# A graph layer with a mixture-of-experts layer on one core: ScalarE's order, the opening, the filling rows and the last batch rearranged

**Trace summary.** How to read it: one execution, slowest core, us unless ns; L and a number is a source line. 1 busy time by engine, 2 the same in 40 slices (tenths; PEclk the granted TensorE clock), 3 DMA queues, 4 the chain that set the end, 5 groups by cost and what they waited for, 6 DMA issues and landing times.

```text
span 1343.9 us, 24311 instructions
## 1 busy us (share of the span) xinstructions
PE 1243.0 (92%) x6928; PEld 712.1 (53%) x6928; DVE 1090.5 (81%) x2094; ACT 964.9 (72%) x1032; POOL 979.3 (73%) x806
## 2 busy tenths in 40 slices
PE   0899999989998999899989999998999996999994
PEld 0345454444444544454445444544455476999994
DVE  7879897979797979798979897989797855456875
ACT  1886979597859786978697869786878753455552
POOL 1678687888788868886888788778877856566665
PEclk9999999989998999899999999999999999999997
DMA  9634242434243424332433333334225332335664
GB/s 260 163 100 123 74 108 73 126 80 110 69 127 80 110 69 127 83 105 78 120 100 88 96 102 104 94 87 111 79 66 173 90 94 82 98 95 167 191 170 142
DMA packets 179007, 148.27 MB, mean 110 GB/s; under 512 B 85080, under 2 KB 157152, under 8 KB 178912
## 3 DMA queue, kind: packets, MB, share of 16 engines
q1 hardware_dynamic: 145376, 91.56, 25.4%
q0 software_dynamic: 25088, 51.50, 14.1%
q10 hardware_dynamic: 8448, 4.20, 1.1%
HBM read 97.80 MB, written 32.59 MB: 97 GB/s over the span
## 4 chain that ended last, share of the span: by engine, by line
PE 62%; DVE 14%; issue 11%; ACT 4%; POOL 3%; DMA 3%; SPq 2%; DVEq 1%; ACTq 0%; POOLq 0%
PE slot L1237 44%; PE slot L1336 9%; PE rk_ps L1345 4%; DVE onehot L840 4%; DVE agg L850 2%; POOL dispatched L541 2%; ACT xs L616 2%; POOL near L530 1%; PE slot L1320 1%; ACT pay L646 1%; SPq L392 1%; PE fin_ps L1273 1%; DMA xin<-in_x 1%; PE fin_ps L1267 1%; DVE stats L810 1%
## 5 line engine op out<-in xcount | busy, mean ns | idle before, releaser
L1237 PE MATMUL slot<-onehot,xparts 128*128 128x512 f16 x4352 | 967.3, 383 | 39.4 <-DVE onehot L840 38.4
L530 POOL DMA_INDIRECT near<-feat,nb_row x512 | 656.9, 1283 | 225.4 <-issue 152.4
L1237 PEld LDWEIGHTS slot<-onehot,xparts 128*128 128x128 f16 x4352 | 428.9, 99 | 545.1 <-issue 57.1
L602 ACT ACTIVATE onehot<-onehot,one 128x2048 f16<-128x2048 f16 x192 | 372.6, 1988 | 0.0
L850 DVE TENSOR_TENSOR agg<-slot,agg 128x512 f32<-128x512 f32 x256 | 174.9, 683 | 96.5 <-PE slot L1237 91.9
L594 ACT ACTIVATE onehot<-rank_t,slot_bias 128x2048 f16<-128x2048 f16 x96 | 186.7, 1992 | 79.8 <-PE slot L1237 79.7
L594 ACT ACTIVATE onehot<-shared,slot_bias 128x2048 f16<-128x2048 f16 x96 | 186.6, 1991 | 72.9 <-PE slot L1237 62.9
L541 POOL DMA_INDIRECT dispatched<-pay,pos_i x128 | 172.5, 1348 | 49.1 <-issue 37.8
L578 POOL DMA_INDIRECT pair_rows<-onehot x144 | 144.9, 1006 | 76.7 <-issue 60.3
L1336 PE MATMUL slot<-onehot,xs 128*128 128x128 f32 x1152 | 155.9, 279 | 7.6 <-DVE xs L1065 6.6
L756 DVE TENSOR_TENSOR_SCAN shared<-shared 128x1024 f16<-128x1024 f16 x64 | 146.7, 2292 | 2.2
(11 more groups left out here) (147 smaller groups left out, 791.9 us busy)
## 6 DMA issues: line engine op xcount, KB each, us to landing
adj_in<-in_adj SPq DMA_DIRECT2D x64, 512.0 KB, 4.7
onehot<-dispatched SPq DMA_DIRECT2D x144, 64.5 KB, 1.9
near<-feat,nb_row POOLq DMA_INDIRECT x512, 2.5
near<-pair_rows SPq DMA_DIRECT2D x16, 512.0 KB
xin<-in_x SPq DMA_DIRECT2D x8, 512.0 KB
feat<-fill SPq DMA_DIRECT2D x4, 1024.0 KB
feat<-xs SPq DMA_DIRECT2D x8, 512.0 KB, 6.4
shared<-in_L_ffn_w SPq DMA_DIRECT2D x2, 2048.0 KB
```

Of the source, the lines that this page charges most:

```text
L530: pool.indirect_dma_start(out=near[:, i, c, :], out_offset=None, in_=feat[:, :], in_offset=bass.IndirectOffsetOnAxis(ap=nb_row[:, h, i, c: ...
L602: last = act.activation(part, part, ACT.Relu, bias=one[:, 0:1], scale=-1.0)
L1237: last = pe.matmul(bank[r][:, :], xparts[:, h, j, part_, :], onehot[:, r, j * CH:(j + 1) * CH], start=(j == 0 and part_ == 0), stop=(j == ...
```

**Starting point.**

| what | before |
|---|---|
| time, median of 3 | 1342.49 us (1341.07 to 1343.22) |
| the profiled execution | 1345.65 us, span 1343.9 us, mean granted TensorE clock 0.978 |
| busy PE / DVE / ACT / POOL | 92% / 81% / 72% / 73% |
| opening: VectorE starts its last rank (L761) | 18.94 us |
| opening: SyncE issues the stores that fill `feat` (L392) | 5.70 us, for 12.68 us |
| opening: four transposes (L373) issued | 24.50 to 33.76 us |
| opening: first slot product (L1237) / first gather (L530) | 38.45 us / 42.58 us |
| the last gathered load of pairs is issued (L450) | 1332.85 us, its data used from 1336.79 us |

**Reference program.**

```python
# x (8, 1024, 128) f32, adj (8, 1024, 1024) int32 with about 3% ones; 16 experts, hidden 256, top 2
def gnn(A, X, W, b):                       # X is layernorm(x)
    mask = A != 0
    vals, idx = top_k(where(mask, -arange(N), -inf), 25)     # the first 25 neighbours
    feats = where(valid, X[idx], -inf)
    agg = feats.max(axis=2)
    agg = where(degree <= 25, maximum(agg, 0.0), agg)
    return relu(concatenate([X, agg], -1) @ W + b)

def ffn(x, gate_w, gate_b, w1, w2, w3):    # x is layernorm(x)
    top_probs, top_idx = top_k(softmax(x @ gate_w + gate_b), 2)     # then divided by their sum
    # each token goes to its two experts: (silu(x @ w1[e]) * (x @ w2[e])) @ w3[e], weighted and summed

x = x + gnn(adj, layernorm(x), W, b)
x = x + ffn(layernorm(x), ...)
```

**Patch.**

- In the slot loop ScalarE takes the two square roots (`root1`, `root2`) after the one-hot work of their slot, no longer before; the payload rows of the chunk behind move from slot 12 to 11 in second halves, `apply1` from 11 to 12, `hi_part` from 12 to 13; VectorE's `ln1_scale` and `lo_part` move one slot later.
- `feat` holds two batches in turn and no longer eight, so a quarter as many rows are filled at the start, and a store to it waits until the gathers from the old rows are reduced. Small weights are loaded through ScalarE's queue. In the opening layernorm is done between the ranks, the features are stored between the second and third transpose, the adjacency loads come after the transposes, VectorE builds all of the first three one-hots, and finds the first neighbours after them. The first chunk reduces its gathered rows later (slots 8, 11, 13, 16).
- The filling rows are stored right after the routing of the next-to-last half batch, 640 rows for each expert and no longer 128, before the rows of tile 16 are loaded; the scatter of the last half batch waits for them and overwrites. The steps of the last half batch come one to three tiles earlier.
- The last batch is loaded, combined and stored in 8 single tiles on two DMA queues (SyncE's and ScalarE's), no longer in two groups of four, and the last exponential follows the last expert result.

```diff
-    REDUCED = (4, 9, 12, 15)
+    REDUCED, FIRST_REDUCED = (4, 9, 12, 15), (8, 11, 13, 16)
     MERGE_AT, GNN_AT = 3, 6
-    ROOT2_AT, SCALE2_AT, PAY_AT, X2_AT, LOGIT_AT, LOGITS_AT = 7, (8, 10), (9, 12), (10, 13), (12, 15), (12, 16)
-    LN1_AT, ROOT1_AT, SCALE1_AT, XS_AT, HI_AT, LO_AT = 8, 9, 10, 11, 12, 14
+    ROOT2_AT, SCALE2_AT, PAY_AT, X2_AT, LOGIT_AT, LOGITS_AT = 7, (8, 10), (9, 11), (10, 13), (12, 15), (12, 16)
+    LN1_AT, ROOT1_AT, SCALE1_AT, XS_AT, HI_AT, LO_AT = 8, 9, 11, 12, (12, 13), 15
...
+    TAIL_ROWS = CH + P
...
-    feat = nc.dram_tensor("feat", (B * FEAT, C), f32).ap()
+    feat = nc.dram_tensor("feat", (2 * FEAT, C), f32).ap()
...
-        NEAR_AT, MERGED_AT, PRODUCT_AT, X1_AT, STATS_AT, VAR_AT, RSTD_AT, APPLY_AT = 0, 0, 1, 2, 3, 4, 5, 6
-        TURN_AT, LOGITP_AT, LOGITD_AT, PICK_AT, RANKP_AT, RANKD_AT, SEND_AT, MAP_AT = 8, 9, 10, (11, 12), 14, 15, 15, 17
+        NEAR_AT, MERGED_AT, PRODUCT_AT, X1_AT, STATS_AT, VAR_AT, RSTD_AT, APPLY_AT = 0, 0, 1, 1, 2, 3, 4, 4
+        TURN_AT, LOGITP_AT, LOGITD_AT, PICK_AT, RANKP_AT, RANKD_AT, SEND_AT, MAP_AT = 6, 7, 8, (9, 10), 12, 12, 12, 14
...
+        def load_last(eng, tiles):
+
+            eng.wait_ge(s_res, QT * (2 * B - 4))
+            for u in range(UN):
+                eng.wait_ge(s_yst[u], 16 * (B + 1))
+            for i in tiles:
+                eng.dma_start(pairs_in[:, 2 * (B - 1) % GB + i // QT, i % QT, :],
+                              pair_rows[2 * (LAST + i) * P:2 * (LAST + i + 1) * P, :].rearrange("(p c) d -> p (c d)", c=2))\
+                    .then_inc(s_tail[i], 16)
+
+        def store_last(eng, i):
+
+            eng.wait_ge(s_res, LAST + i + 1)
+            eng.dma_start(out_rows[(LAST + i) * P:(LAST + i + 1) * P, :], res[:, 2 * (B - 1) % GB + i // QT, i % QT, :])\
+                .then_inc(s_tail_out, 16)
...
+                if not isinstance(b, int):
+                    sp.wait_ge(s_red, 2 * CT * (b - 1) + 1)
+                    sp.nop(nofuse=True)
+                sp.dma_start(feat[ds((b % 2) * FEAT, N), :].rearrange("(t p) c -> p t c", p=P), xs[:, :, :])\
...
-            sp.dma_start(w_gnn[:, :, :], W.rearrange("(k p) o -> p k o", p=P)).then_inc(s_w, 16)
-            sp.dma_start(bias_bc[:, :], bias.rearrange("(a o) -> a o", a=1).broadcast_to([P, C])).then_inc(s_w, 16)
-            sp.dma_start(gw[:, :], gate_w).then_inc(s_w, 16)
-            sp.dma_start(gb_bc[:, :], gate_b.rearrange("(a o) -> a o", a=1).broadcast_to([P, NE])).then_inc(s_w, 16)
             sp.wait_ge(s_const, N_CONST)
 
-            for i in range(B * N // FILL):
-                sp.dma_start(feat[i * FILL:(i + 1) * FILL, :].rearrange("(e p) c -> p e c", p=P),
-                             fill[:, :, 0:C]).then_inc(s_absent, 16)
-            sp.dma_start(feat[B * N:B * FEAT, :], fill[0:B, 0, 0:C]).then_inc(s_absent, 16)
-            sp.wait_ge(s_absent, 16 * (B * N // FILL + 1))
+            sp.dma_start(feat[0:FILL, :].rearrange("(e p) c -> p e c", p=P), fill[:, :, 0:C]).then_inc(s_absent, 16)
             for i in range(CT):
                 turn(0, 0, i)
+                if i == 1:
+                    sp.wait_ge(s_absent, 32)
+                    store_features(0)
+            for i in range(CT):
                 load_adj(1, i)
-            store_features(0)
...
-                    row = sp.value_load(cnt_fill[0:1, e:e + 1], min_val=0, max_val=NE * REGION - P)
-                    sp.dma_start(dispatched[ds(row, P), :], fill[:, e, :]).then_inc(s_filled, 16)
+                    row = sp.value_load(cnt_fill[0:1, e:e + 1], min_val=0, max_val=NE * REGION - TAIL_ROWS)
+                    sp.dma_start(dispatched[ds(row, TAIL_ROWS), :].rearrange("(i p) c -> p i c", p=P),
+                                 fill[:, e:e + 1, :].broadcast_to([P, TAIL_ROWS // P, PW])).then_inc(s_filled, 16)
...
+            sp.wait_ge(s_filled_at, 1)
+            sp.wait_ge(s_numbered, 1)
+            fill_up()
             for j in range(UN, PAIR_TILES):
-                if j == FILL_AT:
-                    sp.wait_ge(s_filled_at, 1)
-                    sp.wait_ge(s_numbered, 1)
-                    fill_up()
                 if j == SAFE:
-                    sp.wait_ge(s_filled, NE * 16)
                     sp.wait_ge(s_scat, 2 * TILES * 16)
                     sp.wait_ge(s_fill, 16)
                     sp.wait_ge(s_red, CT * NCHUNK)
...
                         load_pairs(q)
 
 
-            for b in range(B - 2, B):
-                for u in range(UN):
-                    sp.wait_ge(s_yst[u], 16 * (b + 2))
-                for q in range(2 * b, 2 * b + 2):
-                    load_pairs(q)
+            for u in range(UN):
+                sp.wait_ge(s_yst[u], 16 * B)
+            for q in range(2 * B - 4, 2 * B - 2):
+                load_pairs(q)
+            load_last(sp, range(0, NB, 2))
+            for i in range(1, NB, 2):
+                store_last(sp, i)
...
+                    pool.wait_ge(s_filled, NE * 16)
...
-                    if fin and s == ROOT2_AT:
-                        root2(k - 1)
                     if fin and s == PAY_AT[h if prep else 0]:
                         apply2(k - 1, 1 - h)
                     if fin and s == X2_AT[h if prep else 0]:
                         evac_x2(k - 1)
                     if not prep and s == SHARE_AT:
                         shares(0, TILES - NB, B - 1)
-                    if prep and h and s == ROOT1_AT:
-                        root1(b + 1)
                     if prep and h and s == XS_AT:
                         apply1(k + 1, b + 1)
-                    if prep and h and s == HI_AT:
+                    if prep and h and s == HI_AT[1]:
                         hi_part(k + 1, b + 1)
-                    if prep and not h and s == HI_AT:
+                    if prep and not h and s == HI_AT[0]:
                         second_chunk(k + 1)
                     for step, ahead in ((finish_onehot, s + AHEAD), (distances, s + AHEAD + 1)):
                         if ahead in ACT_SLOTS:
                             step(k, h, ahead)
                         elif prep and ahead - S in ACT_SLOTS:
                             step(k + 1, 1 - h, ahead - S)
-
+                    if fin and s == ROOT2_AT:
+                        root2(k - 1)
+                    if prep and h and s == ROOT1_AT:
+                        root1(b + 1)
+
+            act.dma_start(w_gnn[:, :, :], W.rearrange("(k p) o -> p k o", p=P)).then_inc(s_w, 16)
+            act.dma_start(bias_bc[:, :], bias.rearrange("(a o) -> a o", a=1).broadcast_to([P, C])).then_inc(s_w, 16)
+            act.dma_start(gw[:, :], gate_w).then_inc(s_w, 16)
+            act.dma_start(gb_bc[:, :], gate_b.rearrange("(a o) -> a o", a=1).broadcast_to([P, NE])).then_inc(s_w, 16)
+            act.wait_ge(s_const, N_CONST)
+            act.dma_start(feat[FILL:2 * FEAT, :], fill[0:2 * FEAT - FILL, 0, 0:C]).then_inc(s_absent, 16)
             root1(0)
             apply1(0, 0)
             hi_part(0, 0)
-            act.wait_ge(s_const, N_CONST)
-            for s in range(AHEAD + 1):
-                if s in ACT_SLOTS:
-                    distances(0, 0, s)
-                    if s < AHEAD:
-                        finish_onehot(0, 0, s)
+            act.sem_inc(s_dist, 2)
+            act.wait_ge(s_oha, 1)
...
+            evac_y(PAIR_TILES - 1)
             shares(TILES - NB, TILES, B + 1)
-            evac_y(PAIR_TILES - 1)
-            for q in range(QUADS - 4, QUADS):
+            for q in range(QUADS - 4, QUADS - 2):
                 store_result(q)
+            load_last(act, range(1, NB, 2))
+            for i in range(0, NB, 2):
+                store_last(act, i)
...
+            def first_act_onehot():
+
+                wait(dve, s_slot, ACT_SLOTS[0] - reused_after(0, ACT_SLOTS[0]) + 1)
+                dve.tensor_scalar(onehot[:, ring(0, ACT_SLOTS[0]), :], rank_t[0], float(SG + ACT_SLOTS[0] + 1), None, ALU.is_equal)\
+                    .then_inc(s_oha, 1)
...
-                    dve.tensor_copy(cnt_fill[:, :], taken[:, B + 1, :]).then_inc(s_filled_at, 1)
...
+                    reduced = FIRST_REDUCED if isinstance(k, int) and k == 0 else REDUCED
+                    if s in reduced:
+                        near_reduce(k, b, h, reduced.index(s))
...
+                            dve.tensor_copy(cnt_fill[:, :], taken[:, B, :]).then_inc(s_filled_at, 1)
...
+                if i == 0:
+                    ln1_stats(0, 0)
+                if i == 1:
+                    ln1_scale(0)
+            lo_part(0)
+            for s in range(AHEAD):
+                if s == ACT_SLOTS[0]:
+                    first_act_onehot()
+                make_onehot(0, 0, s)
             dve.wait_ge(s_const, N_CONST)
             for i in range(CT):
                 find_members(0, i)
             dve.wait_ge(s_fe, 1)
             neighbour_rows(0, 0)
-            lo_part(0)
-            for s in range(AHEAD):
-                make_onehot(0, 0, s)
```

(63 more changed lines are left out.)

**Outcome.** The kernel now needs 2.6% less time.

The changed kernel takes 1308.84 us (median; 1307.39 to 1310.28), the kernel before 1342.86 us in the same series: a ratio of 0.9743, 95% interval 0.9718 to 0.9768, or 34.0 us less. The forecast was 1289 us with a range of 1271 to 1308, so the time ended 20 us above it and just outside the range.

What follows compares the result with a forecast made beforehand. The prediction took TensorE to bound the kernel, with GpSimd's gathers limiting the slot loop's gain. Its terms, 9 + 29 + 12 + 3 = 53 us off 1342.5 us, gave 1289 us, range 1271 to 1308.

Steps and rivals of the forecast that it cites:

- one of four terms: Whole kernel: savings of 9 us in the opening, 29 in the slot loop, 12 in the expert part, 3 in the tail.
- The opening: Kernel start: transposes no longer queue behind the table's filling; first product at 28 to 30 us, 9 us earlier.
- The slot loop: Slot loop: TensorE's payload waits and lower clock go, 41 us at most; GpSimd's gathers bind first, so 29 us.
- the 17 us set for it: Slot loop: the clock's drops to its lower level after payload waits cost about 17 us more over the loop.
- the 12 us that the prediction set aside: Slot loop: savings of 41 us at most were taken as only 29 us, because GpSimd is nearly full.
- The expert part: Expert part: larger filling stores, some 18 us, just fit ahead of tile 16; saves 10 us and 2 us of clock.
- The old stall: Expert part, kernel before: TensorE's 10.3 us wait for rows stood behind 12 us of filling stores on SyncE.
- its extreme: Slower case, about 1350 us: GpSimd stalls every batch 4 us more and filling rows hold tile 16 by 20 us; slower 0.03.
- The tail: Kernel end: last loads land in pieces and the last exponential no longer precedes the last result; saves 3 us.

**Why the prediction was wrong: one of four terms went the other way.**

**The main cause of the outcome.** The kernel became 34.0 us faster (1342.86 to 1308.84 us) above all because in the slot loop ScalarE writes the payload rows before it does the next batch's layernorm. With the order of the slot loop alone put back (ScalarE's square roots, payload and layernorm, and two VectorE steps that moved with them), the kernel took 1335.27 us, TensorE waited 28.2 us for the payload where the changed kernel waits 2.8 us, and the slot loop took 1047.8 us for 1018.4 us. Which of the moved steps counts most was not separated. The rest of the gain is the opening: with that order put back, 9.3 us remained.

**The opening: right in its total, with some luck.** The step was that the transposes no longer stand behind the filling of the feature table, so that the first product starts at 28 to 30 us, 9 us earlier. It starts at 28.0 us for 38.45 us. Two parts of the sum were off and nearly cancelled. The last rank ended at 23.4 us and not near 22 us, and a transpose took 3 to 4 us to land and not the 6 us assumed. The start is set by the ranks, by way of one transpose and one one-hot.

**The slot loop: right in mechanism and in its total.** The step was that 24 us of waits and up to 17 us of lower clock go, but that GpSimd's instructions, 4.4 us a batch short of filling it, bind first and leave about 29 us. The loop fell by 29.0 us. A batch is now 127.3 us, and GpSimd's busy time plus the 0.3 us between its instructions is 127.2 us of it. The granted clock of a batch with such waits was 0.97 to 0.99; it is now 1.00, the full 2.4 GHz. The clock was worth less than the 17 us set for it: the slot products are busy 9.5 us less (957.8 for 967.3 us). With one gather in eight left out (the eighth neighbour is not looked at) the kernel took 1299.91 us, VectorE's waits for gathered rows were gone, and the loop took 1010.8 us. So the bound by GpSimd was real, but had it not been there only 7.6 us more would have come, not the 12 us that the prediction set aside: at 126.4 us a batch TensorE, busy for over 99% of it, is itself the bound.

**The expert part: wrong.** The step was that 12 us of filling stores leave the path, and that the five times larger stores fit ahead of tile 16, as 5.3 MB at 290 GB/s take 18 us. This was to bring 12 us, and the stretch from the first expert tile to TensorE's end became 2.2 us longer. The stores held their queue for 29.1 us, tile 16's rows were issued behind them, and TensorE waited 11.2 us where it had waited 10.3 us before, at another tile. The stores start 5.5 us after the expert part does, and tile 16 comes due 32.5 us into it, so 18 us would have fitted and 29 us with what was still queued did not.

The mis-sized term is the stores' rate. The 290 GB/s was read from weight loads that ran shortly before; during the filling all queues together moved 196 GB/s. It is the bytes that hold the queue: with 4.23 MB more in the same sixteen stores it was held 19.4 us longer and TensorE's wait grew by 20.0 us. The row, which has 516 bytes (128 values and a number), is most of the reason for the low rate. With sixteen more stores of 512-byte rows (4.19 MB) TensorE's wait grew from 11.2 to 17.8 us, with sixteen more of 516-byte rows (4.23 MB) to 36.5 us. The stores themselves took 11.3 and 26.7 us longer to issue. But such a row was slow only in a close stream: a packet of SyncE's queue took 48.7 ns in the changed kernel and 25.3 ns in the kernel before, where the same rows went out in stores of 128 rows, one every 1.1 us. What makes the stream slow, the length of the rows or where they begin, stays open. There was evidence ahead of the run: in the kernel before, rows of 512 bytes filled the feature table at 345 GB/s, while a store of 516-byte filling rows, a little later, ran at about 200 GB/s.

The old stall was misread as well: SyncE had first waited 8.0 us for the counts of the last half batch, and its small stores then held it for 17.4 us and not 12.

The Trainium skill, page "DMA: Bandwidth & Descriptors", section "How a descriptor splits into AXI transactions", says that a descriptor (the move of one contiguous piece) is split into transfers of 256 bytes and a leftover, and that one which does not begin on a 256-byte boundary costs extra beats of 32 bytes. The runs agree in direction (185 GB/s with rows of 516 bytes, 251 GB/s with half of the rows of 512). An estimate from that page is about 20 beats for 16, a quarter more. The extra stores held SyncE 2.4 times as long (26.7 for 11.3 us), and the same kind of row took 25.3 ns a packet in one place and 48.7 ns in another, so the measurement decides on the size.

With the filling rows alone put back as they were, and all else of the change kept, the kernel took 1302.97 us and TensorE's wait was 5.3 us. So moving them cost about 5 us, and the last half batch's earlier routing, to which the prediction gave no value, seems to have been worth about the same: without the move the old wait falls from 10.3 to 5.3 us, as SyncE waits 3.7 us for the counts and no longer 8.0 us. The routing was not put back in a run of its own. The prediction saw this failure only as its extreme, 20 us at tile 16 within a path to 1350 us, and gave any slower outcome 3 chances in 100.

**The tail: right in direction, mis-sized.** The step was 3 us from smaller loads on two queues and a later exponential; it brought 1.1 us. The first pair arrives 1.3 us sooner after its load's issue (2.7 for 3.9 us). But combining tile by tile alternates two operations that depend on each other and takes 5.3 us for 4.3 us. The last scatter but one still holds GpSimd for 3.1 us as before. The Trainium skill, page "DMA: Bandwidth & Descriptors", section "Issuing engines are not separate DMA queues", says that loads from several engines run on the same 16 DMA engines, and that only the sequencer's time is saved. The trace fits in that eight loads are out in 1.8 us. That the smaller first piece brings the rest was not tested.

**The sum.** The terms were 9 + 29 + 12 + 3 = 53 us; the profiled executions show 10.4 + 29.0 - 2.2 + 1.1 = 38.3 us. 14.2 of the 14.7 us between them are the expert part's term, which rested on the filling stores.

**What to carry to other kernels.**

When stores are moved to a place where they must fit into a gap, take their rate from stores of the same row that follow each other as closely: rows of 516 and of 512 bytes cost 26.7 and 11.3 us for about the same bytes here, and spaced stores of the slow row showed nothing of it. Waits that go can be credited only down to the next engine's full period, and "full" is busy time plus the gaps between its instructions: GpSimd at 81% busy in the loop was the bound. A stall that stands behind a queue is removed only if what stood in the queue gets shorter or goes after; moved ahead of another tile, it stalls that tile.

**What the runs showed of the hardware that was not expected.**

- Four bytes more in a row made a close stream of stores far slower: 4.23 MB in rows of 516 bytes held SyncE 26.7 us longer and added 25.3 us to a wait, 4.19 MB in rows of 512 bytes 11.3 and 6.6 us. With the rows of 512 bytes mixed in, all queues together moved 251 GB/s, for 192 GB/s without the extra stores.
- The same 516-byte rows were not slow when their stores were spaced: 25.3 ns a packet with one store of 128 rows every 1.1 us, 48.7 ns in the stream.
- The waits for the payload, 3.5 us each, cost more than themselves. The granted clock of a batch was 0.97 to 0.99 with them and 1.00 without, and the 4352 slot products took 967.3 us busy with them (in the kernel before, and again with the old order put back) and 957.8 us without.
- GpSimd's gathers kept their length when the loop around them became shorter: 1283 ns on average before and 1287 ns after.
